# Latent attention on Trainium2: transposes ahead of the context slice in TensorE's order

### What is the reference?

```python
def _L0_xattn_ref(hidden_q, kv_c, Wq, w_kc_q, w_kc_kv, W_qr, W_kr, Wo):
    ...
    q_hk = (hidden_q @ Wq.T).reshape(b, s, H, K)
    q_big = jnp.einsum('bshk,hkq->bshq', q_hk, w_kc_q)
    ...
    q_r = jnp.einsum('bshq,hqr->bhsr', q_big, W_qr)
    k_r = jnp.einsum('bld,hdr->bhlr', kv_rope, W_kr)
    scores = jnp.einsum('bhsr,bhlr->bhsl', q_r, k_r)
    attn = jax.nn.softmax(scores, axis=-1)
    ctx_c = jnp.einsum('bhsl,bld->bhsd', attn, kv_rope)
    ctx_lat = jnp.einsum('bhsd,hkd->bshk', ctx_c, w_kc_kv)
    out = ctx_lat.reshape(b, s, H * K) @ Wo.T
    return out
```

### What was edited?

In each unit the transposes of the unit ahead (u - 1) are issued directly behind the scores (and the queries, in the first units), and the slice of contexts, or the outputs, behind them. Unit 22 has had this order already and keeps it. No instruction is added or left out, and no semaphore or buffer is changed; the other engines' programs are the same.

```diff
@@ -1725,18 +1725,16 @@
             self.scores(pe, u)
             if u + 1 < len(self.JOBS):
                 self.queries(pe, u + 1)
+            if u:
+                self.transposes(pe, u - 1)
             turn = u - self.PER - 1
             if u == 5 * self.PER + 1:
                 self.outputs(pe, 0, range(PAIRS), 7)
             elif u == 5 * self.PER + 2:
-                self.transposes(pe, u - 1)
                 self.context(pe, 4, self.SLICES[0])
                 self.context(pe, 4, self.SLICES[1])
-                continue
             elif turn >= 0:
                 self.context(pe, turn // self.PER, self.SLICES[turn % self.PER])
-            if u:
-                self.transposes(pe, u - 1)
```

### What does the profiler show before the change?

One profiled execution on the slowest core, in us unless ns is written; L12 is line 12 of the kernel. 1 busy time (PEld: TensorE's weight loads), 2 busy tenths in 40 slices (PEclk: granted clock), 3 DMA queues, 4 the chain that ended last, 5 costly groups with the idle time before them and its releaser, 6 DMA issues. The chain is left out here.

```text
span 731.4 us, 16640 instructions; the slowest of 8 cores (725.3 to 731.4 us)
## 1 busy us (share of the span) xinstructions
PE 644.3 (88%) x6836; PEld 500.0 (68%) x6836; DVE 436.2 (60%) x939; ACT 337.3 (46%) x783; POOL 188.5 (26%) x189
## 2 busy tenths in 40 slices
PE   2977998988898889998997799999999997769998
PEld 2766786877877777877795565665666796536775
DVE  1697878787978768752555676676566125362111
ACT  2846561556335542432322566766466213452221
POOL 1042007310362005523241223333232102241121
PEclk9999999999999989997997899999999998999999
DMA  6124000600033020655104800000000099001700
GB/s 186 41 88 145 4 3 9 226 3 3 2 115 119 4 88 1 187 171 162 41 1 138 251 1 1 1 1 1 1 1 1 8 322 364 24 1 65 259 1 8
DMA packets 13099, 55.71 MB, mean 76 GB/s; under 512 B 2592, under 2 KB 6304, under 8 KB 8928
## 3 DMA queue, kind: packets, MB, share of 16 engines
q1 hardware_dynamic: 12880, 54.39, 22.5%
q10 hardware_dynamic: 144, 0.26, 0.1%
HBM read 54.46 MB, written 0.13 MB: 75 GB/s over the span
## 5 line engine op out<-in xcount | busy, mean ns | idle before, releaser
L1238 DVE SCALAR_TENSOR_TENSOR dn_ct<-dn_raw,dn_cw,dn_ct 128x256 f32<-128x256 f32 x192 | 87.6, 520 | 0.7 <-ACT dn_ct L1050 0.5
L1743 POOL TENSOR_SCALAR mla_prob<-mla_prob,mla_rec 128x1601 f32<-128x1601 f32 x32 | 51.4, 1607 | 114.1 <-DVE mla_rec L1819 114.1
L1793 DVE TENSOR_REDUCE mla_nh<-bank 128x1 f32<-128x800 f32 x64 | 60.6, 986 | 12.5 <-PE bank L1672 12.3
L774 PE MATMUL bank<-xnT,dn_w 128*128 128x256 f32 x256 | 64.6, 405 | 2.8 <-DVE dn_AT L1282 1.3
L1672 PE MATMUL bank<-mla_rot,mla_q 64*128 64x400 f32 (+1 forms) x256 | 57.0, 558 | 3.5 <-ACT xnT L216 2.5
L774 PEld LDWEIGHTS bank<-xnT,dn_w 128*128 128x128 f32 x256 | 49.9, 202 | 11.6 <-issue 3.0
L1769 ACT ACTIVATE mla_prob<-bank,mla_nm 128x800 f32<-128x800 f32 x32 | 29.7, 929 | 59.1 <-DVE mla_nm L1796 59.1
L1706 PE MATMUL bank<-mla_PT,mla_kv 128*64 128x256 f32 (+1 forms) x416 | 51.1, 386 | 2.0 <-ACT mla_cT L1755 2.0
L1688 PE MATMUL bank<-ident,mla_prob 128*128 128x128 f32 x384 | 48.2, 273 | 3.1 <-DVE mla_PT L1808 3.1
L1200 POOL TENSOR_TENSOR dn_R<-dn_vp,dn_ks 128x512 f32<-128x512 f32 x8 | 10.0, 1268 | 146.9 <-DVE dn_ks L1343 146.9
L1688 PEld LDWEIGHTS bank<-ident,mla_prob 128*128 128x128 f32 x384 | 44.2, 144 | 4.4 <-DVE mla_PT L1808 4.3
(11 more groups left out here) (279 smaller groups left out, 1373.3 us busy)
## 6 DMA issues: line engine op xcount, KB each, us to landing
moe_ring<-in_m_w SPq DMA_DIRECT2D x16, 1152.0 KB, 15.8
dn_w<-in_dn_w SPq DMA_DIRECT2D x3, 2048.0 KB, 9.1
dn_wz<-in_dn_wz SPq DMA_DIRECT2D x4, 1024.0 KB, 9.7
dn_wo<-in_dn_wo SPq DMA_DIRECT2D x4, 1024.0 KB, 10.3
fold_square<-in_mla_square SPq DMA_DIRECT2D x4, 768.0 KB, 6.4
fold_wide<-in_mla_wide SPq DMA_DIRECT2D x4, 640.0 KB, 5.5
dn_w<-in_dn_w SPq DMA_DIRECT2D x2, 1024.0 KB, 10.4
fold_low<-in_mla_low SPq DMA_DIRECT2D x1, 1536.0 KB, 8.5
```

The source lines that it names most:

```text
L774: last = nc.tensor.matmul(m.bank[:, bank, SEQ * a:SEQ * a + SEQ], w[:, k, 2 * hf + a, HW * ch:HW * ch + HW], m.xnT[:, k, :], start=(k == 0 ...
L1238: t.scalar_tensor_tensor(out=ct[s][:, ch, j], in0=raw[:, ch, j, i:i + SEQ], scalar=cw[s][:, j, ch, i:i + 1], in1=ct[s][:, ch, j], op0=ALU. ...
L1743: self.nc.gpsimd.tensor_scalar(self.prob[:, u % 2, :], self.prob[:, u % 2, :], self.rec[:, u % 2:u % 2 + 1], 1.0, ALU.mult, ALU.mult).then ...
L1793: nc.vector.tensor_reduce(self.nh[:, u % 2, half:half + 1], m.bank[:, 2 * half:2 * half + 2, 0:width], mybir.AxisListType.XY, ALU.max, neg ...
```

### What were the times without the change?

| | |
|---|---|
| time, median of 3 | 732.28 us (732.05 to 733.32) |
| profiled execution, its own time | 733.28 us |
| its span, slowest core | 731.4 us (cores 725.3 to 731.4) |
| TensorE busy (matmul) | 644.3 us, 88% |
| VectorE, ScalarE, GpSimd busy | 60%, 46%, 26% |
| mean granted TensorE clock of the slowest core | 0.967 |
| latent loop: its transposes | 411.3 to 570.4 us |
| granted clock from 411 to 572 us | 1.00 in each stretch of 20 us |

### What was predicted before the run?

It took the latent loop as bound by a two-unit ring through GpSimd's scaling, 10.86 us with the slice. 732.3 us plus 13.6 (13.2 for some 24 units, 0.4 for the first outputs) gave 745.9 us, range 741 to 750.

### What happened to the run time?

The kernel now needs 2.6% more time.

| | before | changed |
|---|---|---|
| time, median | 732.8 us | 752.29 us (750.33 to 754.13) |
| profiled execution, its own time | 733.28 us | 751.57 us |
| its span, slowest core | 731.4 us | 749.8 us |
| mean span of the 8 cores | 728.8 us | 745.4 us |
| latent loop, unit 5 to unit 31 | 130.8 us | 148.4 us |

The ratio is 1.0256, 95% interval 1.0223 to 1.029: slower, by the medians by 19.5 us. Some executions of most of the kernels here ran in a slower state, in which cores of one die or of both show a lower granted clock; the ratios leave them out, the medians count them (before, one of four, at 763.06 us; without it the median is 732.28 us). The last line of the table is the distance between the two instructions of VectorE that join the maxima of units 5 and 31 (written "mla_nm"); it is the same on all 8 cores to 0.1 us, which makes it the sharpest measure of this loop.

What follows compares the result with a forecast made beforehand.

Steps and rivals of the forecast that it cites:

- the slice fills the wait for GpSimd before and stands behind it after: Latent loop, TensorE: the 1.52 us slice of contexts ran while TensorE would else wait for GpSimd; moved, it precedes the next scores.
- the one of two units through GpSimd: Latent loop: maxima, GpSimd's scaling, transposes, slice, scores, next maxima but one; claimed to become 10.86 us, 5.43 a unit.
- the ring through GpSimd, 9.31 us for two units: Latent loop before the change: maxima, scaling, transposes, scores, next maxima but one; claimed to set the pace, 4.65 us a unit.
- 6.66 us from maxima to transposes: Latent loop: the first term of the 10.86 us for two units, from a unit's maxima to its transposes.
- a slice of 12 passes: Latent loop, TensorE: claimed to take 1.52 us, against 1.95 for 16 passes; 1.63 on average entered the 10.86 us.
- From scores to maxima: Latent loop: the last term of the 10.86 us, from the scores to the next maxima but one, about 1.0 us.
- For four units: Latent loop: four units claimed to take 21.7 us against 19.5 before, +2.2 us.
- six groups: Latent loop: some 24 units with a slice on the path, claimed to add 6 x 2.2 = 13.2 us.
- the lost wait of each group's first slice: Latent loop, every fourth unit: the first slice's wait for copies of the transposes goes, 0.9 us, already counted in 21.7.
- The unit with the outputs: Latent loop, the unit with the first outputs: claimed to grow by 0.4 us.
- all else unchanged: Rest of the kernel: no work added or removed; the loop's growth claimed to stand on the end, +13.6 us in sum.
- the priced ring: Latent loop: two units through GpSimd's scaling with the moved slice, claimed at 10.86 us, 5.43 a unit.

### Why the prediction had the direction right and the size too small

The loop is measured here from the instruction of VectorE that joins the maxima of unit 5 to that of unit 31, the same on all cores to 0.1 us. A ring is a closed chain of waits from a step of one unit to the same step of a later one. The rest tile is the 65 positions behind the 12 full tiles: its transpose goes first, into PSUM bank 4. The last four transposes of the unit use bank 4 again and wait until it is copied out, and this copy stands in VectorE's program behind the maxima of the next unit.

The main cause of the slowdown: the slice of contexts, 1.5 to 1.95 us of TensorE's time in each unit, left a place where TensorE had to wait for GpSimd anyway and entered the path from one unit's maxima to the next. The loop from unit 5 to unit 31 grew from 130.8 to 148.4 us. These 17.6 us split in two. With the copy of the rest tile moved from VectorE to ScalarE the same order of TensorE's work took 141.3 us: so 10.5 us come with the slice in the ring that goes through GpSimd, and 7.1 us more from a tighter ring that goes through VectorE's copy.

Point by point:

- The prediction said that the slice fills the wait for GpSimd before and stands behind it after. Right. In the kernel before TensorE's weight loads waited 5.6 us for GpSimd's result between 435 and 565 us; in the changed kernel they waited 22.7 us, in 23 units, between 435 and 590 us, and the slice of 1.52 us followed between the transposes and the scores.
- It said that the ring which grows is the one of two units through GpSimd, to 10.86 us, 5.43 a unit. This step failed. The ring that paced the changed loop is one of one unit: maxima 1.90, copy of the rest tile 0.30, last four transposes 0.66, slice 1.45, half of the scores 0.92, small gaps, together 5.47 us, and 5.90 with the longer slice. Halving GpSimd's scaling (1.60 to 0.94 us) left the loop at 148.4 us; with the copy out of that ring the same halving took off 8.1 us.
- It named the ring through GpSimd, 9.31 us for two units, as one of two that set the pace before. The rows do not bear that out: between two settled units the chain of the kernel before runs from ScalarE's exponentials over the sum and the reciprocal straight to VectorE's next maxima:

```profile
501.67 1.02 ACT mla_prob L1769 x2
...
504.06 0.16 DVE mla_rec L1819
504.22 0.04 issue
504.26 1.90 DVE mla_nh L1793 x2
```

GpSimd's result lay ready at 505.92, while TensorE was busy with the slice until 506.21. So the 9.31 us held some slack.
- The GpSimd ring after the change was therefore priced a little high: with the copy on ScalarE it showed in the chain at 10.53 us, not 10.86, and units took 5.33 us. The prediction took 6.66 us from maxima to transposes; in the changed kernel, with TensorE idle, it was 6.43 us (maxima at 472.16, first transpose at 478.59). And it took 1.52 us for a slice of 12 passes, a length that overlaps the next matmul; in the chain the slice counts 1.45 us. From scores to maxima its row has 1.08 us (507.78 to 508.86), entered as about 1.0; the ring with the copy on ScalarE had 1.01.
- For four units it said 21.7 us against 19.52, +2.2. Measured: 22.28 against 19.4 on average, +2.9. In six groups that makes 17.3 in place of 13.2 us. Of the 4.1 us between, 0.7 are the groups before, two of which were shorter than the one read (18.96 us, units 5 to 9). The other 3.5 are a miss that another one hid in part: with the copy on ScalarE the six groups took 127.4 us where the prediction had 130.2, so the ring through GpSimd was 2.8 us too dear, and the ring through VectorE's copy brought 6.3 us on top of the 127.4.
- It counted the lost wait of each group's first slice as a gain already within the sum. The waits did go: in the changed kernel the first slice starts with no wait for copies. But with only the six first slices moved the loop grew by 4.7 us, 0.78 for each: the gain is smaller than the price in the very same unit, as its sum for four units also had it.
- The unit with the outputs: +0.4 us said, +0.3 measured between units 21 and 23 (14.37 to 14.69 us). That is luck: with the copy on ScalarE the same stretch took 13.88 us, 0.5 less than before, so the +0.3 is 0.8 us of the ring that the prediction did not see, on a small gain.
- It held all else unchanged. From the last maxima to the end the eight cores' mean went from 169.2 to 170.5 us, while unit 5 came 2.2 us earlier (428.7 to 426.6), and the median grew by 1.9 us more than the loop. Mean spans grew by 16.6 us, the medians of the slowest core by 19.5. Which part of this remainder belongs to the change, and which to how the slowest core falls, stays open.
- The range of 741 to 750 us held only the priced ring and some noise; it had no room for a second ring behind it, and 752.3 us fell outside.

Could the copy have been seen ahead? The page of before had it: the weight loads of the full transposes (L1688) were idle 4.4 us, 4.3 of them for "DVE mla_PT L1808", the rest tile's copy (18.6 and 18.5 us in the page of the changed kernel). Of this, 3.7 us lay between 400 and 435 us, in the first units, which have no slice of contexts ahead of the transposes and so already run them early (there copies of queries, 0.87 us in the unit at 414 us, stand ahead of the rest tile's copy as well). The rest, 0.6 us, is one wait, in unit 22, the only later unit of the kernel before that had its transposes ahead of the slices. It has the very pattern of the changed one, as its timeline shows:

```profile
516.04 1.89 DVE L1793 TENSOR_REDUCE mla_nh<-bank 128x1 f32<-128x800 f32 x2 [0.61 <-PE bank L1672]
...
517.02 1.04 PE L1688 MATMUL bank<-ident,mla_prob 128*128 128x128 f32 x8
517.96 0.16 DVE L1796 TENSOR_TENSOR mla_nm<-mla_nh 128x1 f32<-128x1 f32 x1
518.04 0.29 DVE L1808 COPY mla_PT<-bank 65x128 f32<-65x128 f32 x1
...
518.38 0.66 PE L1688 MATMUL bank<-ident,mla_prob 128*128 128x128 f32 x4 [0.33 <-DVE mla_PT L1808]
```

The transposes stand in two pieces, x8 and x4, with TensorE's matmuls waiting 0.33 us between them for the copy, which stands behind the maxima. In the settled units of the kernel before the transposes came late against the maxima, and the same group reads x12 with no gap. So the one unit that already had the new order showed the wait that the others would get.

### What carries over to other kernels?

When work moves off a wait, list every wait inside the block that now runs earlier, and not just the one at its head. A block that starts earlier meets other engines at another point of their programs: here a copy of 0.3 us, queued on VectorE behind 1.9 us of maxima, was harmless as long as the block came late. For each such wait write down its ring, how many units it spans, and take the longest per unit; halving a suspect is a good test, since it costs one line and moves nothing if another ring holds.

TensorE's busy share says little about that: between 435 and 565 us its matmuls were busy 127.08 of 130 us before and 115.66 after, and in both cases rings of waits set the pace, before mostly the one through VectorE's maxima and ScalarE's exponentials. The Trainium skill (page "Perfetto Trace Analysis", section "Identifying the Most-Contended Engine") warns that the matmul busy share is no good measure of how close TensorE is to its limit; this case agrees: before, the matmuls were busy for 98% of the time, and yet the chain between settled units ran through VectorE and ScalarE, while the weight loads were busy for 78.17 of the same 130 us.

### What did the runs show of the hardware?

The loop is far more regular than the kernel. Its length from unit 5 to unit 31 agreed to 0.1 us between the 8 cores of each profiled execution, and the changed kernel and the one with halved scaling both had 148.4 us. The joining instruction of the loop's first unit, though, started anywhere between 392.5 and 399.6 us in the changed kernel, core by core. A difference of a few microseconds is therefore read from the stage, not from the median of the slowest core.

GpSimd's scaling took 1.60 us for 1601 elements a partition and 0.94 us for 800, so by an estimate, which takes the time as linear in the size, about 0.28 us of it did not shrink (0.66 us saved for 801 elements, so 0.66 for the 800 that are left, and 0.94 less 0.66).
